# Mixture-of-experts loop: second products four tiles behind the first instead of two

**Trace summary.** One profiled execution on the slowest core, in us unless ns is written; L12 is line 12 of the kernel. 1 busy time (PEld: TensorE's weight loads), 2 busy tenths in 40 slices (PEclk: granted clock), 3 DMA queues, 4 the chain that ended last, 5 costly groups with the idle time before them and its releaser, 6 DMA issues. The chain is left out here.

```text
span 1459.1 us, 28290 instructions
## 1 busy us (share of the span) xinstructions
PE 1060.8 (73%) x6833; PEld 870.5 (60%) x6834; DVE 809.7 (55%) x2855; ACT 561.6 (38%) x1647; POOL 868.6 (60%) x800
## 2 busy tenths in 40 slices
PE   3599889267385998932589981987779775489982
PEld 2599889243285998932588881433344323489982
DVE  5434534466863332436555643479866995555642
ACT  1356567456143665730133431441244112133441
POOL 3768764720075887372788674448623881688675
PEclk9899999778767999975699996899899887599996
DMA  8858587200043776630468871000000000278884
GB/s 244 260 192 256 182 270 243 68 1 0 0 146 115 241 233 204 209 87 6 148 228 261 282 251 55 1 0 0 1 0 0 0 0 0 96 233 271 277 271 139
DMA packets 198072, 199.54 MB, mean 137 GB/s; under 512 B 21492, under 2 KB 139590, under 8 KB 197958
## 3 DMA queue, kind: packets, MB, share of 16 engines
q1 hardware_dynamic: 123138, 136.22, 27.4%
q0 software_dynamic: 16384, 33.59, 8.0%
q10 hardware_dynamic: 58436, 28.41, 6.7%
HBM read 52.27 MB, written 49.02 MB: 69 GB/s over the span
## 5 line engine op out<-in xcount | busy, mean ns | idle before, releaser
L635 ACT ACTIVATE gelu_hid<-gelu_hb,gelu_weights 128x128 f32<-128x128 f32 x736 | 210.5, 370 | 135.4 <-PE gelu_hb L551 115.8
L551 PE MATMUL gelu_hb<-gelu_xsT,gelu_weights 128*128 128x128 f32 x1472 | 205.2, 285 | 7.1 <-issue 6.9
L562 PE MATMUL gelu_ob<-w,gelu_hid 128*128 x1472 | 200.7, 281 | 10.1 <-DVE gelu_ys L865 10.1
L551 PE MATMUL swiglu_hb<-swiglu_xsT,swiglu_weights 128*128 128x128 f32 x1472 | 202.7, 283 | 0.0
L551 PEld LDWEIGHTS gelu_hb<-gelu_xsT,gelu_weights 128*128 128x128 f32 x1472 | 189.4, 202 | 7.8 <-issue 7.3
L562 PEld LDWEIGHTS gelu_ob<-w,gelu_hid 128*128 128x128 f32 x1472 | 185.6, 198 | 10.5 <-issue 10.5
L551 PEld LDWEIGHTS swiglu_hb<-swiglu_xsT,swiglu_weights 128*128 128x128 f32 x1472 | 186.2, 199 | 0.5
L865 DVE TENSOR_TENSOR gelu_ys<-gelu_ob,bias 128x128 f32<-128x128 f32 x184 | 51.7, 291 | 232.2 <-PE gelu_ob L562 215.5
L1047 POOL DMA_INDIRECT slots_x<-gelu_xn,gelu_index x128 | 126.6, 989 | 75.1 <-DVE gelu_index L825 38.2
L856 DVE TENSOR_TENSOR swiglu_hid<-swiglu_sil,swiglu_hb 128x256 f32<-128x256 f32 x184 | 77.0, 419 | 152.7 <-ACT swiglu_sil L639 93.2
L1047 POOL DMA_INDIRECT slots_x<-swiglu_xn,swiglu_index x128 | 126.2, 986 | 51.1 <-issue 32.1
(11 more groups left out here) (352 smaller groups left out, 1969.2 us busy)
## 6 DMA issues: line engine op xcount, KB each, us to landing
gelu_weights<-w SPq DMA_DIRECT2D x184, 258.0 KB
swiglu_weights<-s SPq DMA_DIRECT2D x184, 256.0 KB
gelu_xs<-slots_x SPq DMA_DIRECT2D x46, 256.0 KB
slots_y<-gelu_ys ACTq DMA_DIRECT2D x92, 128.0 KB
swiglu_xs<-slots_x SPq DMA_DIRECT2D x46, 256.0 KB
slots_y<-swiglu_ys ACTq DMA_DIRECT2D x92, 128.0 KB
slots_x<-zeros SPq DMA_DIRECT2D x2, 1984.0 KB, 12.5
raw_s<-in_L_ffn_w ACTq DMA_DIRECT2D x12, 256.0 KB
```

The source lines that it names most:

```text
L551: last = pe.matmul(hb[j][:, c * P:(c + 1) * P], weights[:, j, c * P:(c + 1) * P], xsT[j // SET][:, j % SET, :], start=True, stop=True)
L562: last = pe.matmul(o, hid[:, r, c * P:(c + 1) * P], w2[:, bass.ds(e, 1), c, :].rearrange("p a d -> p (a d)"), start=c == 0, stop=c == CH - 1)
L635: last = act.activation(hid[:, j % RING, c * P:(c + 1) * P], hb[j][:, c * P:(c + 1) * P], ACT.Gelu, bias=weights[:, j, FF + c:FF + c + 1])
```

**Starting point.**

- median of 3 runs: 1459.46 us (1455.53 to 1462.85)
- profiled execution: its time: 1460.91 us
- profiled execution: its span: 1459.1 us
- granted TensorE clock, mean: 0.864 of full
- PE / PEld busy: 1060.8 us (73%) / 870.5 us (60%)
- DVE / ACT busy: 809.7 us (55%) / 561.6 us (38%)
- POOL busy: 868.6 us (60%)
- GELU activations (ACT L635): x736, 370 ns each
- first products, GELU (PE L551): x1472, 205.2 us busy
- second products, GELU (PE L562): x1472, 200.7 us busy

**Reference program.**

```python
# GELU: 8 experts, top 2, 128 -> 512 -> 128
h = gelu(einsum('bsd,edf->bsef', x, w1) + b1)
expert_out = einsum('bsef,efd->bsed', h, w2) + b2
out = layernorm(einsum('bse,bsed->bsd', gate_probs, expert_out))
# SwiGLU: 8 experts, top 2, 128 -> 256 -> 128
y = einsum('tei,ehi->teh', silu(x @ w1.T) * (x @ w3.T), w2)
out = einsum('te,teh->th', expert_w, y)
# each: x = x + 0.5 * mixture(layernorm(x))
```

**Change tried.**

`LAG` goes from 2 to 4: behind the first products of tile s come the second products of tile s - 4. The ring `hid` stays at four places, `hb` at four banks, `ob` and `ys` at two. The stores, the copies out of `ob` and the end of the loop are moved to fit; after the last first products four second products are left in place of two.

```diff
-    LAG, RING = 2, 4
+    LAG, RING = 4, 4
...
                     first_products(s, j, i)
                     if not (first and j < LAG):
-                        second_products(s - LAG, (j - LAG) % BODY, expert_of(j))
+                        second_products(s - LAG, j, expert_of(j))
...
                 if last:
                     for d in range(LAG):
-                        second_products(NTILES - LAG + d, BODY - LAG + d, expert_of(BODY + d))
+                        second_products(NTILES - LAG + d, d, expert_of(BODY + d))
...
-                    if (j - LAG) % SET == 0:
-                        k = (j - LAG) // SET - 1
-                        if not (first and k < 0):
+                    if j % SET == 0:
+                        k = j // SET - 3
+                        if not isinstance(i, int) or i * 2 + k >= 0:
                             store(i * 2 + k, k % 2)
...
-            for k in range(NTILES // SET - LAG, NTILES // SET):
+            for k in range(NTILES // SET - 3, NTILES // SET):
                 store(k, k % 2)
...
-                    if j % SET == SET - 1 and not (first and j < LAG):
-                        output(i * 2 + j // SET - 1, (j // SET + 1) % 2, i if j >= LAG else i - 1,
-                               experts[u * BODY + j - SET + 1:u * BODY + j + 1])
+                    if j % SET == SET - 1 and not first:
+                        output((i - 1) * 2 + j // SET, j // SET, i - 1, experts[u * BODY + j - SET + 1:u * BODY + j + 1])
...
                 if last:
-                    output(NTILES // SET - 1, 1, ITERS - 1, experts[BODY:BODY + SET])
+                    for half in range(2):
+                        output(NTILES // SET - 2 + half, half, ITERS - 1, experts[BODY + half * SET:BODY + (half + 1) * SET])
```

More of the change, by code:

```diff
@@ L326, in mixture @@
     ITERS = NTILES // BODY
-    LAG, RING = 2, 4
+    LAG, RING = 4, 4
     BANKS = BODY
     DIGITS = UNROLL * BODY
-    assert ITERS * BODY == NTILES and E ** DIGITS <= 2 ** 24 and 2 * SET == BODY and LAG <= SET and LAG + BODY <= DIGITS
+    assert ITERS * BODY == NTILES and E ** DIGITS <= 2 ** 24 and 2 * SET == BODY and LAG == BODY == RING and LAG + BODY <= DIGITS
     upto = lambda p: TILE0[p] // BODY
```

**After the run.** The kernel now needs 2.7% more time.

The changed kernel took 1502.03 us, median of 10 runs (1498.49 to 1507.58), against 1462.09 us for the kernel before in the same session (10 runs): ratio 1.0274, 95% interval 1.0251 to 1.0298, so about 40 us slower. The profiled execution has a span of 1500.4 us, 41.3 us above the one before.

The account below looks back on a forecast made before the run. In the GELU loops PE was taken as nearly gapless, with a second loop of activation, weight load, token load and transpose almost as long. 1459.5 + 23 + 10 - 2 = 1490 us, range 1471 to 1506.

Parts of the forecast that it names:

- A later GELU activation: GELU loops: each activation starts one second product (0.9 us) later, about 8.7 us an iteration against 7.7; 26 iterations, +23 us.
- Later stores: All four passes: set releasing last gathers finishes two slots later, less two second products; about 2.5 us each, +10 us.
- VectorE's longer slack in SwiGLU: The multiply on DVE gets longer slack, worth at most the 3.6 us PE waited for it; 2 us taken off.
- The way to the other side: Token load lands sooner than 3.7 us, later activation fits the slack, longer distance hides DVE waits: 1453 us; faster 0.05.

**Why the prediction came out right, and where its sum was wrong.**

**Main cause.** The change costs 40 us (1502 against 1462), most of it because the outputs that release GpSimd's gathers are stored two tiles later, and a pass meets that at two groups of gathers, one behind the other: those of part 1 and of part 2 of its four parts of tokens. With nothing done to the kernel before but to let GpSimd wait for one set of two tiles more ahead of its gathers, it took 1493.1 us against 1461.7: 31.5 us (26 to 39 by the 95% interval), about three quarters of the effect. GpSimd's waits for stores were 36.9 us before, 84.9 with the change, and 71.3 with the late release alone. That run imitates the later stores and is not the same as them: it explains the whole delay of the first GELU pass and of the two SwiGLU passes to within 1.5 us, but 5.9 of the 19.8 us of the second GELU pass.

The forecast was 1490 us within 1471 to 1506, slower with a chance of 0.89. Direction and range held, and the mechanisms it named are there. That the sum came within 12 us is in part luck: it ranked the two large terms the wrong way round, and both were mis-sized, in opposite directions:

- **A later GELU activation, +23 us: the mechanism is right, the term twice too large.** With four hidden places and a distance of four tiles, the activation waits for the second product issued just behind the first product of its own tile. The loop of activation, weight load, token load and transpose went from 7.84 to 8.65 us in the changed kernel, where 8.7 was forecast, and to 8.58 us when the kernel before had this wait added. But that wait alone made the kernel 10.4 us slower, not 23, and four more hidden places in the changed kernel gave back 7 (net of 10 us that PE then waited longer for VectorE). The failed step was to multiply one turn's 0.9 us by 26 iterations. Where the pass waits for something else anyway, a slower loop costs little: with the wait added, PE waited 9.0 us longer for tokens but 7.3 us less for VectorE's copies, and the gathers of part 2 in the first GELU pass started 1.6 us later, in the second 5.3 us.

- **Later stores, +10 us: three times too small.** It counted 2.5 us for each pass, once, as two tile slots less the two second products that moved behind the set. Three things were left out. First, those two products did not shorten the way: in the changed kernel with the activation not held, the first products of tile 47, behind which the set that releases part 1 was completed before the change, came 0.7 and 0.2 us sooner after the start of the two GELU passes, not the 1.8 us of two second products (132.3 and 132.7 us, against 133.0 and 132.9 before; in SwiGLU these times differ by 3 us from run to run and show nothing). Second, a pass has two releases in series: the gathers of part 1 wait for their set, take some 37 us of GpSimd, and then those of part 2 wait for theirs. In three of the four passes the change delayed both (by 6.1 and 10.5 us, 13.3 and 19.8, 4.4 and 9.0), in the first SwiGLU pass only the later one (by 4.7). In GELU, VectorE also waits for that series before it finishes the tokens of part 0, and PE waits behind it: 5.6 us in the second pass, hardly more than the 4.6 before, but later by as much as the gathers are. Third, in SwiGLU the copy that leads to the last release slipped in VectorE's program order behind a combine that itself waits for the gathers of part 1, so that the last gather of part 1, a combine, a copy and a store all stand in one row ahead of the gathers of part 2; to put the combine behind the copy gave back 5 us.

- **VectorE's longer slack in SwiGLU, -2 us: nothing.** The multiply got two more tiles of time ahead of the second products that read it, but PE waited for it 3.6 us before and 3.8 us after.

- **The way to the other side** supposed that the token load would land sooner on a queue with less to do. It took 3.7 us from issue to transpose, as before.

**What was not in the prediction at all:** in the second GELU pass, whose part 2 gathers start 19.8 us later, the release gives 5.9 us (late release alone) and the activation 5.3 us (wait added alone). The rest is about the size of a meeting of VectorE and GpSimd: a gate operation of 0.26 us came to lie in GpSimd's additions on `x` and took 8.90 us, and PE stood 2.67 us behind it. With the gates one iteration earlier, the gathers of part 2 in that pass started 9.1 us sooner and the kernel took 1497.1 us, 5 us less than the changed one. Before the change the same meeting was in the first GELU pass (10.25 us for two such operations, PE waited 5.46 us); there the change weakened it to 4.42 us and PE did not wait. With the held activation removed by four more hidden places, it came in both GELU passes (10.1 and 10.0 us for one operation, PE waited 6.05 and 5.58 us). So the position of a side task, not its work, decided it.

The single parts (31.5, 10.4 and about 5 us) add up to more than 40: they overlap, and the 95% interval of a time from four runs is some 6 us to either side. With the held activation and the combine both out of the changed kernel, 19 us of the 40 stay; how they divide between the later stores and the meeting is open, since no run has all three out. Not tried was a distance of four with a release as early as before, since the products do not exist earlier.

**What to carry to other kernels.**

To issue a product later in a pipeline whose PE stays full costs nothing on PE (here it was 4.8 us less busy); it costs wherever its result is awaited. List every wait on that result, on all engines, and ask for each what lies behind it and whether the waits are in series: a delay can be paid again at every such wait that nothing hides. And when a result moves by some tiles in an in-order stream, look at what it now stands behind. Before a variant is read as the effect of its edit, look whether such a meeting has moved in or out of it.

**What the runs showed of the hardware.**

A VectorE operation that reads two tensors in SBUF did not run beside GpSimd's additions on SBUF: 128x96 elements took 8.90 us in place of 0.26, from 542.87 to 551.77, where the additions ran from 542.39 to 551.65. Operations that read PSUM and SBUF went through: before the change, two copies out of the product bank with the bias took 0.57 us at 536.57, in the midst of such additions (532.94 to 542.21), and 0.57 us outside them. The Trainium skill, SBUF — State Buffer, section "Who interferes with whom", states that a VectorE instruction with two SBUF inputs contends with a GpSimd instruction that reads SBUF, and one with at most one SBUF input, outside the two-port modes, does not; the trace agrees in both.

After PE's wait of 2.67 us at 554.71 the next two groups of eight matmuls took 1.92 and 1.82 us in place of 1.06, with a granted clock of 0.63 over 554.5 to 559.0 and 0.99 from 559.0 to 564.0 (0.5 is the lower level, 1.2 GHz): the wait cost about 1.6 us more after it had ended.
